# Attention with a routed expert layer: feeding order at the start, evacuation shares and buffers at the end

### Which function is being tuned?

```python
# x: (8, 4096, 1024) f32; one of the 8 sequences per core
q, k, v = split(x @ W_qkv + b_qkv, 3)                    # D = 1024, one head
a = softmax(q @ k.T / sqrt(1024)) @ v @ W_out + b_out
h = layernorm(x + a)
# experts: groups of 16 tokens; 16 x 4 = 64 experts, inner size 64
logits = einsum('btd,des->btes', group(h, 16), controller) + tie
perm   = logits == max over the 16 tokens of the group
sel    = einsum('btd,btes->besd', group(h, 16), perm)
inner  = relu(einsum('besd,esdf->besf', sel, f1) + bias)
inter  = einsum('besf,esfd->besd', inner, f2)
y = layernorm(h + einsum('besd,btes->btd', inter, perm))
```

### What does the change do?

- Front: the points at which pieces are queued move (`feed_to`), more of them ahead of an evacuation. Five small loads on GpSimd's queue move behind piece 30. The last two of the 32 value tiles are computed after the first scores and softmax are queued; the x tiles and the first query block no longer wait for all values.
- Second product: h for the residual is loaded into four slots (in WC) in place of two (in CB). The normed second half of a tile is written to three homes, then five, in place of two; for two pairs of them the inner activations lie in another order (`INN`), so that a quarter of them comes free at a time. The norm of the first half goes from VectorE to GpSimd. VectorE evacuates four, two and two pieces of the first three parts in place of four each, and after that the last piece of each part, queued behind that part's statistics.

```diff
     fed_n = [0]
-    feed_to(13)
+    feed_to(15)
     am_done = evacuate(list(product(AM, wq, wk, 0, 0)))
-    feed_to(22)
-    GP.wait(fed[16])
-    d_bo = dma(GP, "bo", BO, bout_d)
...
-    d_gl = dma(GP, "gl", GLM[:], glmask_d)
+    feed_to(23)
     am_done += evacuate(list(product(AM, wq, wk, 0, 1)))
-    feed_to(26)
+    feed_to(27)
...
-    feed_to(28)
+    feed_to(35)
+    GP.wait(fed[30])
+    d_bo = dma(GP, "bo", BO, bout_d)
+    d_cb = dma(GP, "cb", CB[:], ctrl_d)
+    d_id = dma(GP, "id", IDT[:], ident_d)
+    d_fb = dma(GP, "fb", FBT[:], fbias_d)
+    d_gl = dma(GP, "gl", GLM[:], glmask_d)
     w2_done = evacuate(list(product(W2, wv, wo, 16, 0)))
-    feed_to(34)
+    feed_to(42)
     w2_done += evacuate(list(product(W2, wv, wo, 16, 1)))
-    feed_to(40)
...
-    for t in range(NT):
+    def values(t, bank_of):
         if t % 8 == 0:
...
-            feed_to(40 + 2 * (t + 1))
+            feed_to(min(42 + 2 * (t + 1), 64))
...
-            bk = (t * 2 + h) % 8
+            bk = bank_of(h)
...
-            VE.wait(done, t_wc)
+            VE.wait(done, t_co2)
...
+    for t in range(NT - 2):
+        values(t, lambda h: (t * 2 + h + 2) % 8)
...
-            SP.wait(xr_free[i - 3] if i >= 3 else v_T)
+            SP.wait(xr_free[i - 3] if i >= 3 else t_co)
...
-            dst = A[:, INN + pr * 256:INN + (pr + 1) * 256].rearrange("p (b g i) -> p g b i", g=2, b=4)
+            dst = A[:, INN:INN + 8192].rearrange("p (b r g i) -> p r g b i", b=4, r=32, g=2)[:, pr]
...
-                              A[lo:hi, INN + pr * 256 + b * 64:INN + pr * 256 + (b + 1) * 64],
+                              A[lo:hi, INN + b * 2048 + pr * 64:INN + b * 2048 + (pr + 1) * 64],
...
-        return CB[:, (m % 2) * 512:(m % 2 + 1) * 512]
+        return WC[:].bitcast(BF16)[:, (m % 4) * 512:(m % 4 + 1) * 512]
...
-        q.wait(lgm_tok[NT - 1], sw_tok[14] if m >= 52 else co_tok[m - 2] if m >= 2 else None)
+        q.wait(c_tok[NT - 1], sw_tok[14] if m >= 52 else co_tok[m - 4] if m >= 4 else None)
...
-        if m + 2 < 52:
-            load_hr(m + 2)
+        if m + 4 < 52:
+            load_hr(m + 4)
...
-            second = WC[:, (m % 2) * 512:(m % 2 + 1) * 512]
-            C.wait(sh_tok[t // 4], y_dma[last_second[m % 2]] if last_second[m % 2] else c_tok[NT - 1])
-            last_second[m % 2] = m
+            if b == 0:
+                place_y = i % 3
+            else:
+                place_y = homes_taken[0] % 5
+                homes_taken[0] += 1
+            second = homes[place_y]
+            C.wait(sh_tok[t // 4], home_used[place_y])
+            C.wait(lgm_tok[NT - 1], s_tok[3, 7], s_tok[7, 7] if b else None)
...
-            VE.wait(sh_tok[t // 4], po_tok[m - 8])
-            first_tok[m] = ve(ts, first, first, BN[:, o:o + 1], BN[:, RS + i:RS + i + 1], ALU.subtract, ALU.mult)
+            GP.wait(sh_tok[t // 4], po_tok[m - 8])
+            first_tok[m] = GP.mark(lambda e, f=first, o=o, i=i: e.tensor_scalar(
+                f, f, BN[:, o:o + 1], BN[:, RS + i:RS + i + 1], ALU.subtract, ALU.mult))
...
+    homes = [A[:, INN + k * 1024:INN + (k + 1) * 1024].bitcast(F32) for k in (0, 1)]
+    homes += [CB[:].bitcast(F32)]
+    homes += [A[:, INN + k * 1024:INN + (k + 1) * 1024].bitcast(F32) for k in (2, 3)]
...
-    T.wait(t_ub, v_done)
+    T.wait(t_ub)
+    C.wait(t_co, t_ub)
     q_block(0)
...
     exponent(0)
     turn(0)
+    for t in (NT - 2, NT - 1):
+        t_co_used, v_T = values(t, lambda h: 4 + (t * 2 + h) % 4)
...
-    load_hr(0)
-    load_hr(1)
+    for m in range(4):
+        load_hr(m)
...
-            product2_out(j, k, VE if j < 3 and k % 2 == 0 else C)
+            if j < 3 or k < 7:
+                    product2_out(j, k, VE if (j == 0 and k % 2 == 0) or (0 < j < 3 and k in (4, 6)) else C)
...
             for i in range(4):
                 stats2((j - 3) * 4 + i)
+            product2_out(j, 7, VE)
```

More of the change, by code:

```diff
@@ L237, in build_nc @@
     fed_n = [0]
-    feed_to(13)
+    feed_to(15)
     am_done = evacuate(list(product(AM, wq, wk, 0, 0)))
-    feed_to(22)
-    GP.wait(fed[16])
-    d_bo = dma(GP, "bo", BO, bout_d)
-    d_cb = dma(GP, "cb", CB[:], ctrl_d)
-    d_id = dma(GP, "id", IDT[:], ident_d)
-    d_fb = dma(GP, "fb", FBT[:], fbias_d)
-    d_gl = dma(GP, "gl", GLM[:], glmask_d)
+    feed_to(23)
     am_done += evacuate(list(product(AM, wq, wk, 0, 1)))
-    feed_to(26)
+    feed_to(27)
     T.wait(t_bcb, bank_free[0], bank_free[1], bank_free[2])
@@ L278, in build_nc @@
     bank_free[0], bank_free[1] = t_co2, t_co2
-    T.wait(*w2_done)
-    for t in range(NT):
+    def values(t, bank_of):
         if t % 8 == 0:
@@ L296, in build_nc @@
                           c == 0, c == NC - 1, mark=(c == NC - 1))
-            VE.wait(done, t_wc)
+            VE.wait(done, t_co2)
             bank_free[bk] = ve(tt, V[:, t * 1024 + h * 512:t * 1024 + (h + 1) * 512],
                                bank(bk), CO[:, h * 512:(h + 1) * 512], ALU.add)
-    v_done = t_co_used = bank_free[7]
-    v_T = done
+        return bank_free[bk], done
+    T.wait(*w2_done)
+    for t in range(NT - 2):
+        values(t, lambda h: (t * 2 + h + 2) % 8)
     cast_tok = [None, None]
@@ L385, in row_const @@
         VE.wait(x_land[i], t_wcs, c_tok[i - 1] if i >= 1 else None)
-        c_tok[i] = ve(stt, SCR, XV(i), 1.0, WC[:], ALU.mult, ALU.mult, accum_out=sm(i, 5))
+        c_tok[i] = ve(stt, SCR if i else A[:, PT + 2048:PT + 3072], XV(i), 1.0, WC[:], ALU.mult, ALU.mult, accum_out=sm(i, 5))
     def half_bias(n):
@@ L415, in context @@
         i, h = n // 2, n % 2
+        if n == 0:
+            T.wait(t_co_used)
         for kt in range(16):
@@ L701, in hrv @@
             return A[:, INP[0] + (m - 52) * 512:INP[0] + (m - 51) * 512]
-        return CB[:, (m % 2) * 512:(m % 2 + 1) * 512]
+        return WC[:].bitcast(BF16)[:, (m % 4) * 512:(m % 4 + 1) * 512]
     def load_hr(m, q=SP):
         b, i, half, t = place(m)
-        q.wait(lgm_tok[NT - 1], sw_tok[14] if m >= 52 else co_tok[m - 2] if m >= 2 else None)
-        hr_ld[m] = dma(q, "hr%d" % (m % 2 if m < 52 else m - 50), hrv(m), hsp_d[t * 128:(t + 1) * 128, half * 512:(half + 1) * 512])
+        q.wait(c_tok[NT - 1], sw_tok[14] if m >= 52 else co_tok[m - 4] if m >= 4 else None)
+        hr_ld[m] = dma(q, "hr%d" % (m % 4 if m < 52 else m - 48), hrv(m), hsp_d[t * 128:(t + 1) * 128, half * 512:(half + 1) * 512])
     def combine(m):
@@ L828, in finish2 @@
             o = MV + i * 2
-            second = WC[:, (m % 2) * 512:(m % 2 + 1) * 512]
-            C.wait(sh_tok[t // 4], y_dma[last_second[m % 2]] if last_second[m % 2] else c_tok[NT - 1])
-            last_second[m % 2] = m
+            if b == 0:
[6 more added lines that the diff above has]
+            C.wait(lgm_tok[NT - 1], s_tok[3, 7], s_tok[7, 7] if b else None)
             po_tok[m] = act(second, bank(bk), AF.Identity, scale=BN[:, RS + i:RS + i + 1], bias=BN[:, SH + i:SH + i + 1])
             SP.wait(po_tok[m])
-            y_dma[m] = dma(SP, "yb%d" % (m % 2), y_d[t * 128:(t + 1) * 128, 512:1024], second)
-            VE.wait(sh_tok[t // 4], po_tok[m - 8])
-            first_tok[m] = ve(ts, first, first, BN[:, o:o + 1], BN[:, RS + i:RS + i + 1], ALU.subtract, ALU.mult)
+            y_dma[m] = home_used[place_y] = dma(SP, "yb%d" % (place_y + 20), y_d[t * 128:(t + 1) * 128, 512:1024], second)
+            GP.wait(sh_tok[t // 4], po_tok[m - 8])
+            first_tok[m] = GP.mark(lambda e, f=first, o=o, i=i: e.tensor_scalar(
+                f, f, BN[:, o:o + 1], BN[:, RS + i:RS + i + 1], ALU.subtract, ALU.mult))
             GP.wait(first_tok[m])
@@ L839, in finish2 @@
         bank_free[bk] = po_tok[m]
-    last_second = [None, None]
-    SP.wait(v_T)
-    d_tie[0] = dma(SP, "tie", LGF[:, 128:264], tie_d)
+    homes = [A[:, INN + k * 1024:INN + (k + 1) * 1024].bitcast(F32) for k in (0, 1)]
+    homes += [CB[:].bitcast(F32)]
+    homes += [A[:, INN + k * 1024:INN + (k + 1) * 1024].bitcast(F32) for k in (2, 3)]
+    home_used = [None] * 5
+    homes_taken = [0]
     for i in range(3):
         load_x(i)
-    T.wait(t_ub, v_done)
+    T.wait(t_ub)
+    C.wait(t_co, t_ub)
     q_block(0)
@@ L856, in build_nc @@
     turn(0)
+    for t in (NT - 2, NT - 1):
+        t_co_used, v_T = values(t, lambda h: 4 + (t * 2 + h) % 4)
+    SP.wait(v_T)
+    d_tie[0] = dma(SP, "tie", LGF[:, 128:264], tie_d)
     for n in range(NH + 2):
```

### What did one profiled run look like?

How to read it: one execution, slowest core, us unless ns; L and a number is a source line. 1 busy time by engine, 2 the same in 40 slices (tenths; PEclk the granted TensorE clock), 3 DMA queues, 4 the chain that set the end, 5 groups by cost and what they waited for, 6 DMA issues and landing times.

```text
span 1572.5 us, 24374 instructions; the slowest of 8 cores (1563.3 to 1572.5 us)
## 1 busy us (share of the span) xinstructions
PE 1427.1 (91%) x8592; PEld 675.7 (43%) x8720; DVE 769.0 (49%) x1491; ACT 495.6 (32%) x834; POOL 108.2 (7%) x181
## 2 busy tenths in 40 slices
PE   6799989999999999999999999999999799856773
PEld 2344434444444444444444444444444477621220
DVE  2244424524544453552552454455365366787774
ACT  3331011121221122122212122112212267778894
POOL 0000000000000000000000000000010132001112
PEclk9999999999999999999999999999999899975566
DMA  9782023635463462544464455344143765214435
GB/s 282 233 269 101 0 54 56 108 67 88 88 108 75 81 106 55 108 80 75 87 108 74 81 110 92 68 88 94 44 90 55 199 220 180 69 31 151 155 117 185
DMA packets 222807, 170.30 MB, mean 108 GB/s; under 512 B 175296, under 2 KB 190288, under 8 KB 221664
## 3 DMA queue, kind: packets, MB, share of 16 engines
q1 hardware_dynamic: 214416, 132.75, 35.3%
q0 software_dynamic: 8128, 35.98, 11.3%
q10 hardware_dynamic: 144, 0.01, 0.0%
HBM read 118.62 MB, written 41.94 MB: 102 GB/s over the span
## 4 chain that ended last, share of the span: by engine, by line
PE 80%; DMA 7%; ACT 5%; issue 4%; DVE 3%; SPq 0%; POOL 0%; DVEq 0%; another core or an unknown queue 0%; ACTq 0%; POOLq 0%
PE ps L128 80%; ACT arenaA L137 4%; DMA arenaA<-arenaA 2%; DMA ctrlb<-hsp 2%; DMA vw<-wvt 1%; DMA vw<-wqt 1%; DVE arenaA L142 1%; DMA xT<-hsp 1%; DMA y<-wcrow 1%; DMA bcols<-bcol 0%; DVE bnbuf L148 0%; DVE small L143 0%; DVE xT L689 0%; DVE small L146 0%; SPq L124 0%
## 5 line engine op out<-in xcount | busy, mean ns | idle before, releaser
L128 PE MATMUL ps<-xT,arenaA 128*128 128x512 bf16 x2507 | 563.1, 381 | 15.4 <-ACT arenaA L137 11.8
L128 PE MATMUL ps<-vw,arenaA 128*128 128x512 bf16 (+1 forms) x3028 | 516.8, 374 | 42.3 <-ACT arenaA L137 25.4
L128 PEld LDWEIGHTS ps<-xT,arenaA 128*128 128x128 bf16 x2560 | 247.3, 98 | 309.0 <-issue 21.0
L128 PEld LDWEIGHTS ps<-vw,arenaA 128*128 128x128 bf16 (+1 forms) x3072 | 226.1, 107 | 322.9 <-issue 81.0
L137 ACT ACTIVATE arenaA<-ps,small 128x1024 bf16<-128x1024 f32 x128 | 141.4, 1109 | 518.8 <-DVE small L144 518.8
L146 DVE TENSOR_REDUCE small<-ps 128x1 f32<-128x512 f32 x256 | 175.7, 686 | 247.3 <-PE ps L128 247.0
L137 ACT ACTIVATE arenaA<-ps 128x512 bf16<-128x512 f32 (+2 forms) x312 | 217.0, 769 | 87.6 <-PE ps L128 85.7
L128 PE MATMUL ps<-arenaA,xT 128*128 128x128 bf16 (+1 forms) x1526 | 190.0, 276 | 14.8 <-ACT arenaA L137 8.1
L145 DVE SCALAR_TENSOR_TENSOR arenaA<-ps,small,arenaA 128x1024 f32<-128x1024 f32 x64 | 82.1, 1283 | 188.0 <-PE ps L134 140.2
L128 PEld LDWEIGHTS ps<-arenaA,xT 128*128 128x128 bf16 x1536 | 111.3, 99 | 93.6 <-issue 28.9
L142 DVE CAST arenaA<-ps 128x512 bf16<-128x512 f32 (+1 forms) x136 | 94.9, 733 | 68.3 <-PE ps L128 67.5
(11 more groups left out here) (64 smaller groups left out, 573.6 us busy)
## 6 DMA issues: line engine op xcount, KB each, us to landing
vw<-xt SPq DMA_DIRECT2D x32, 512.0 KB, 9.8
arenaA<-x SPq DMA_DIRECT2D x32, 512.0 KB, 7.2
f1b<-f POOLq DMA_DIRECT2D x32, 256.0 KB, 6.3
hsp<-arenaA POOLq DMA_DIRECT2D x32, 256.0 KB, 4.0
f2b<-f POOLq DMA_DIRECT2D x32, 256.0 KB, 6.2
arenaA<-f1b SPq DMA_DIRECT2D x32, 256.0 KB, 3.3
vw<-f2b SPq DMA_DIRECT2D x8, 1024.0 KB, 5.8
y<-arenaA POOLq DMA_DIRECT2D x32, 256.0 KB, 3.3
```

The source lines that it names most:

```text
L128: fn = lambda e, o=out, l=lhsT, r=rhs, a=first, z=last, k=kw: e.matmul(o, l, r, start=a, stop=z, **k)
```

### How long did it take before?

| | before |
|---|---|
| time, median of 3 | 1575.06 us (1574.24 to 1579.04) |
| profiled execution, its own time | 1574.03 us |
| span of its slowest core | 1572.5 us (the cores: 1563.3 to 1572.5) |
| TensorE busy | 1427.1 us (91%) |
| VectorE busy | 769.0 us (49%) |
| ScalarE busy | 495.6 us (32%) |
| GpSimd busy | 108.2 us (7%) |
| 1366 to 1395 us: TensorE, VectorE, ScalarE busy | 14.19, 28.61, 17.95 us of 29 |
| 1395 to 1440 us: TensorE, VectorE, ScalarE busy | 29.49, 33.16, 39.30 us of 45 |
| 1440 to 1490 us: the same | 35.33, 36.29, 42.38 us of 50 |
| 1490 to 1540 us: the same | 35.05, 34.98, 43.37 us of 50 |

### What was expected?

TensorE was taken as nearly always busy in the front, and waiting for engines emptying PSUM in the experts' second product. About 13 us plus about 22 us made 35: 1575 becomes 1540 us, range 1527 to 1558.

### Did it help?

Faster: a run takes 1.5% less time than it did.

The changed kernel took 1553.13 us (median; 1552.71 to 1554.54), the kernel before 1576.45 us beside it: a ratio of 0.9853, 95% interval 0.9835 to 0.9872. It is faster by 23 us, 13 us short of the predicted 1540 and inside the range.

The account below looks back on a forecast made before the run.

Parts of the forecast that it names:

- The second half gains 17 us behind the first three parts: Experts' second product after its first three parts: overlapping savings from evacuations, residual slots and homes, counted as 17 us, not 31.
- three things: Second product: 13 times 1.04 us of evacuations moved, most of 8.3 us residual wait, 9.3 us store wait; overlapping, counted 17.
- strongest counter-case: Second product: each part's last evacuation waits on VectorE behind four statistics; some 3 us per part gives about 1580; slower 0.06.
- VectorE has room, since GpSimd takes its norms.: Second product: VectorE can take one of eight evacuations from ScalarE, 13 times 1.04 us, because GpSimd does its norms.
- The front gains 13 us: Front: shorter or removed TensorE waits at weights, values and first softmax, and no slowdown afterwards, about 13 us together.
- that hole: Front: TensorE's 3.5 us wait while the first softmax empties its banks, to be filled by two value tiles.
- three savings: Front, weights: about 3 us of a 5.4 us wait, 2.2 for casts queued behind an evacuation, 1.5 for banks reused at once.
- The first three parts gain 5 us: Second product, first three parts: VectorE gives up four of twelve evacuations, saving 5 of its 12.1 us.

### Why was the prediction right in direction and 13 us too hopeful?

The main cause of the 23 us is the buffers of the second product: four residual slots in place of two, and up to five homes for the finished half tiles in place of two. With only these put back the time was 1567.5 us in place of 1553.1, and the second product behind its first parts (the stretch from the fourth to the last, 16th, transpose of a part) took 143.2 us in place of 122.7 (138.6 in the kernel before). The front adds about 8 us, the first three parts 4; the end gives 7.7 back.

- **The second half gains 17 us behind the first three parts.** Measured 15.9: the size was near, in part by luck, for the make-up was wrong. The sum counted three things, held to overlap: four slots, five homes, and 13.5 us of ScalarE's evacuations (the last of eight pieces of each part) given to VectorE. With that share alone undone the stretch stayed the same (122.5 against 122.7 us). In place of 25.5 us for ScalarE and none for VectorE TensorE waited 14.7 and 13.3 us (medians of the cores), VectorE's evacuation standing behind the part's statistics. The prediction named that queue as its strongest counter-case, at 3 us a part; the 13.3 us are about 1 us a part, some 2 us in all above the 10.8 us that the share saves. Another place in VectorE's queue was not tried. The sum also counted waits alone. From the kernel before to the one after, TensorE's idle time in the stretch fell from 37.8 to 32.0 us, and its own busy time from 98.9 to 90.5, at a granted clock of 0.74 in place of 0.61. That second part was not foreseen, and with the old slots and homes it was gone (100.4 us at 0.60). What raises the clock was not tested.
- **"VectorE has room, since GpSimd takes its norms."** This step failed, for the norm had no price on GpSimd. It takes 2.07 us there against 0.53 on VectorE, and with its store's issue 3.3 us a time. The last eight hold GpSimd's queue for 28 us, and eight of the twelve residual loads of the last tiles stand behind all of them, so the stretch behind the last transpose grew from 33.5 to 41.2 us. With these eight norms on VectorE it was 34.0 us and the time 1547.1 us; with the norms left and the loads issued from SyncE's queue 36.9 and 1547.5 us (of both times 2 to 3 us lie in the front, which nothing had altered). Nor was the room needed: with all norms on VectorE the second product behind its first parts was 1.6 us longer. The Trainium skill, page GPSIMD Engine Reference, section Engine selection, gives elementwise work on a tile to VectorE but calls one-input work on GpSimd roughly line-rate; the trace agrees with the first and not with the second: this norm, one tile with two scalars per partition, took four times VectorE's duration (2072 against 532 ns). This term, 0 in the sum and +7.7 measured, is over half of the 13 us.
- **The front gains 13 us.** Measured 8.4 by the last exponent; with the same front the other kernels had 8.3 to 11.0. Two value tiles behind the first softmax did close that hole: the 3.5 us wait is gone. Among the weights the sum counted three savings, 3 of a wait of 5.4 us, 2.2 and 1.5 us. On the slowest cores the 5.4 and the 1.5 us went whole and 0.6 of the 2.2 us stayed, but the new order makes waits of its own. The longest: the evacuation of W2's second part stands in ScalarE's queue behind the cast of an x piece that lands late, at 87.7 us, and TensorE waits 1.5 to 4.2 us for it, by core. With those casts queued behind the evacuation that wait was gone, but the values began at 92.7 us, no earlier than in some kernels without this edit (92.5 to 94.8). All waits of TensorE in the first 275 us fell by 6.7 us, from 29.8 to 23.1.
- **The first three parts gain 5 us.** Measured 4.1, from the last rectifications of the first product to the fourth transpose. No run undid this share alone.

Taken together: 8.4 + 4.1 + 15.9 - 7.7 = 20.7 us by stretches, 21.4 by the medians of the cores' ends; 35 had been predicted.

### What carries over to other kernels?

When work moves to an engine with spare time, price it with that engine's own duration and read what stands behind it in that engine's queue, loads above all: a mean load of 7% said nothing about the last 30 us. Where two engines alternated through two pairs of buffers, taking a twelfth off the busiest one brought nothing, as the piece moved landed behind other work on the next engine; more buffers removed whole waits and kept their gain. Casts of loads that are put ahead of an evacuation in the same queue can hold it back when their data are late.

### What did the runs show of the hardware?

- The same norm of 128 x 512 f32 (in SBUF, in place) took GpSimd 2072 ns and VectorE 532 ns, while a product of 128 x 512 bf16 on GpSimd took 1036 ns in the kernel before.
- VectorE's large instructions did not slow down beside it: its evacuation of 128 x 1024 took 1204 ns and its transpose 4444 ns with GpSimd busy 59.9 of 123 us, against 1204 and 4442 ns in the kernel before, where GpSimd had no norms. A small one did: its 128 x 4 instruction with two tile inputs in SBUF (line 145, six of them) took 225 ns on the mean in place of 162; over all cores 296 ns beside a norm of GpSimd and 152 ns otherwise.
- TensorE's granted clock in the second product was higher where it waited less: on the slowest cores 0.71 over 1387 to 1510 us of the kernel after, 0.62 over 1400 to 1526 us of the kernel before, 0.59 over 1390 to 1520 us with two slots and two homes. The matmuls of the second product took 349 ns on the mean in the kernel after and 372 in the kernel before. Which of the two, clock or waits, follows from the other was not tested.
